# Four products into an unread bank in front of each late TensorE step

## What was changed

A function `keep_busy` waits until the first 14 rows have had their projection added, and then multiplies a bf16 identity by 512 columns of a bf16 weight tile, four times, each into the same bank 7. It is called once at each TensorE tick from 5120 on that has a step, ahead of that step and its waits.

```diff
+            def keep_busy():
+
+                done(pe, "e_added", B - 2)
+                for k in range(4):
+                    mm(PS[:, 7, :], identb[:, :], wI[:, k % 2, 0:BH], True, True)
+
             def beside(at):
                 if at == W_AT["means"]:
                     w_means()
+                if at >= UNIT * (FULL - NG) + HALF * NEXP * 2 and any(at in x for x in PE_STEPS):
+                    keep_busy()
                 if (g := step_at(E_AT, "turn", at)) is not None:
                     e_turn(g)
...
+            PE_STEPS = [E_AT[n] for n in ("turn", "k", "v", "r", "project")] + [F_AT[n] for n in ("turn", "up", "turn2", "down")]
             for at in range(UNIT, LAST_TICK):
```

## The program it belongs to

```python
h = _L0_tok_ref(x, ...)                         # convolution, Fourier transform, layer norm
h = h + _L0_attn_ref(_layernorm(h), ...)        # attention with one head
h = h + _L0_ffn_ref(_layernorm(h), ...)         # attention with 12 heads, MLP, four experts
h = h + _L1_attn_ref(_layernorm(h), ...)        # key, value, receptance; a scan over time; output projection
h = h + _L1_ffn_ref(_layernorm(h), ...)         # layer norm, then:

def bitlinear(x, w, g):
    x_norm = rmsnorm(x, g)
    x_q = activation_quant(x_norm)
    w_q = weight_quant(w)
    return jnp.einsum('bsd,od->bso', x_q, w_q)
h = bitlinear(x, w_in, g_in)                    # 192 -> 1024
up, gate = jnp.split(h, 2, axis=-1)
return bitlinear(jax.nn.silu(gate) * up, w_out, g_out)   # 512 -> 192
```

## The kernel as it stood

| | |
|---|---|
| median of 3 runs | 706.63 us (704.9 to 706.79) |
| the profiled execution's own time | 706.43 us |
| its span | 704.6 us |
| TensorE busy | 625.7 us (89%), 4198 products |
| VectorE, ScalarE, GpSimd busy | 475.8, 379.5, 239.0 us |
| mean granted TensorE clock | 0.962 |

### One profiled run, no edit

The page is one execution under the profiler, slowest core; times in us unless marked ns, Lnnn a source line. Parts: engine busy times, 40 slices in busy tenths (PEclk is TensorE's granted clock), DMA queues, the critical chain, the costliest instruction groups (busy, mean ns, idle before and its releaser), DMA issues. The chain is left out here.

```text
span 704.6 us, 13297 instructions
## 1 busy us (share of the span) xinstructions
PE 625.7 (89%) x4198; PEld 541.3 (77%) x4198; DVE 475.8 (68%) x1230; ACT 379.5 (54%) x1026; POOL 239.0 (34%) x443
## 2 busy tenths in 40 slices
PE   2878789879999989999999999999999999999535
PEld 1666579867777767888999988898789888997422
DVE  6799367767777761333384263766878689968896
ACT  3454344468888884444342235426672657385644
POOL 0388675558878764345200010001100100101101
PEclk9999999989999999999999999999999999999965
DMA  5900122100000001300000000000000000000000
GB/s 172 369 1 1 27 44 42 37 16 16 16 17 18 14 9 26 103 0 1 1 1 1 0 1 1 1 0 1 1 0 1 24 2 1 1 1 23 1 23 23
DMA packets 31327, 18.30 MB, mean 26 GB/s; under 512 B 24682, under 2 KB 29480, under 8 KB 30888
## 3 DMA queue, kind: packets, MB, share of 16 engines
q1 hardware_dynamic: 31272, 17.61, 8.8%
HBM read 16.03 MB, written 1.57 MB: 25 GB/s over the span
## 5 line engine op out<-in xcount | busy, mean ns | idle before, releaser
L588 PE MATMUL PS<-WD,G 128*128 128x192 f32 x960 | 165.2, 327 | 0.0
L588 PE MATMUL PS<-X,WU 128*128 128x512 f32 (+1 forms) x720 | 153.4, 365 | 3.4 <-ACT G L1195 1.4
L588 PEld LDWEIGHTS PS<-WD,G 128*128 128x128 f32 x960 | 155.7, 190 | 1.0
L1195 ACT ACTIVATE G<-PS,cols 128x512 f32<-128x512 f32 (+1 forms) x144 | 88.2, 617 | 113.5 <-PE PS L588 111.9
L588 PEld LDWEIGHTS PS<-X,WU 128*128 128x128 f32 x720 | 120.1, 188 | 28.0 <-ACT G L1195 4.1
L1165 ACT ACTIVATE E<-PS,nmC 128x128 f32<-128x128 f32 x192 | 67.5, 400 | 4.4 <-DVE nmC L1585 4.4
L2174 POOL TENSOR_TENSOR E<-E,rdC 128x512 f32<-128x512 f32 x48 | 49.1, 1041 | 23.8 <-DVE rdC L1598 20.6
L2259 POOL TENSOR_SCALAR rsF<-rsF 128x1 f32<-128x1 f32 x16 | 4.0, 248 | 145.6 <-ACT q2F L1320 145.6
L1375 DVE SCALAR_TENSOR_TENSOR cv<-x,cols,cv 128x512 f32<-128x512 f32 x80 | 48.1, 674 | 7.0 <-ACT cv L1054 7.0
L1165 ACT ACTIVATION_READ_ACCUMULATOR E<-PS,nmC 128x1 f32 x192 | 46.1, 240 | 0.0
L1375 DVE SCALAR_TENSOR_TENSOR H<-PS,comb,H 128x192 f32<-128x192 f32 x64 | 23.7, 408 | 31.9 <-PE PS L588 31.5
(11 more groups left out here) (268 smaller groups left out, 1340.5 us busy)
## 6 DMA issues: line engine op xcount, KB each, us to landing
raw<-in_w_ffn SPq DMA_DIRECT2D x32, 120.0 KB, 2.6
WD<-in_w_ffn SPq DMA_DIRECT2D x1, 2880.0 KB, 15.0
x<-in_x0b SPq DMA_DIRECT2D x1, 1572.0 KB, 6.5
rows<-in_rows SPq DMA_DIRECT2D x1, 1314.0 KB, 9.6
out<-H SPq DMA_DIRECT2D x3, 384.0 KB, 2.6
MIX<-in_w_in SPq DMA_DIRECT2D x1, 1024.0 KB, 5.0
x<-in_x1b SPq DMA_DIRECT2D x1, 786.0 KB, 8.2
x<-in_x0a SPq DMA_DIRECT2D x1, 524.0 KB, 3.9
```

The lines of the kernel that those rows point to most:

```text
L588: return nc.tensor.matmul(o, l, r, start=start, stop=stop, **kw)
L1195: act.activation(q["G"][:, m, 0:size * T], up_bank(m)[:, 0:size * T], ACT.Gelu, bias=cols[:, HB + w * HCH + m:HB + w * HCH + m + 1]).then_ ...
```

## Expected

Behind the last expert product no single engine was taken to set the pace: TensorE, ScalarE and VectorE wait in turn. Terms +1.9 - 0.5 + 1.2 - 0.3 = +2.3 us, plus 1.5 us, gave 710.5 us, range 705.0 to 716.0.

## Measured

Slower: a run takes 0.57% more time than it did.

The changed kernel takes 709.88 us (median of 7 runs, 709.07 to 712.22) against 706.63 us before (median of 7). The ratio is 1.0057, with a 95% interval of 1.004 to 1.0074: slower by about 4 us. The profiled execution took 709.35 us, its span is 707.6 us.

What follows compares the result with a forecast made beforehand.

Steps and rivals of the forecast that it cites:

- A group costs 0.86 us at 2.4 GHz and 1.71 us at 1.2 GHz: Each added group of four products on TensorE was taken to delay the next step by 0.86 or 1.71 us.
- The value product comes 1.9 us later: Key to value: four groups in front cost 3.4 us, less 1.6 from a faster key product, so values come 1.9 us later.
- The projection gains 0.5 us: At the output projection: about 1.4 us gained by the high clock, less 0.9 us for the group.
- The lump of 1.5 us: Added to the sum for groups that still run at 1.2 GHz in the longer gaps: 1.5 us.
- The last up product comes 1.2 us later: Before the last up product five groups add 4.3 us; high clock and old waits return about 3.1, leaving 1.2 us.
- The end gains 0.3 us: At the end of the kernel, 0.3 us was to be gained at the high clock.
- The way in which the time would have come out lower: Groups fall into existing waits, clock stays up, nearly 5 us come back: about 702 us; chance of faster 0.14.

## Looking back

### Why the direction was right, and which terms were not

The forecast was a slowdown to 710.5 us; measured were 709.88 us, by the ratio about 4 us more than before.

**The main cause** of the slowdown is that TensorE takes its products in order, so that a group of four holds back a step whose inputs are there already. With the groups kept only in front of 11 steps for which TensorE had waited anyway, the kernel took 704.73 us, which cannot be told from before (0.9997, interval 0.998 to 1.0013). With groups only in front of the other 13 steps it took 714.41 us (1.0113). The extra products as such cost nothing that shows: with 28 more of them in the long waits the kernel took 708.92 us, no more than the 709.88 us without these 28. The Trainium skill says the same of the order, in "TensorE: Matmul & The Clock Gate", section "The mechanism", on what overlaps: products begin and end in program order. The trace agrees: the output projection of the last two rows began 1.70 us after the group in front of it (679.57 and 677.87 us), although its input was complete at 677.70 us.

Term by term, counted from the start of row 11's up products, the last step of TensorE ahead of the first group:

- **A group costs 0.86 us at 2.4 GHz and 1.71 us at 1.2 GHz.** Right: 0.86 us (660.10 to 660.96) and 1.70 us (677.87 to 679.57). The same page of the Trainium skill, in the section "Wait — 56ns, not 53.3ns?", measures 215.7 ns from start to start for 512 columns at the high clock; four of these are 0.86 us, an estimate that this trace bears out.
- **The value product comes 1.9 us later**, four groups less the gain of a faster key product. Right in its terms, 0.3 us too high: ScalarE's copy of it came 1.61 us later, with the key product at 1.71 instead of 3.30 us.
- **The projection gains 0.5 us**, 1.4 us by the clock less 0.9 us for its group. This step failed. It assumed 2.4 GHz, but the clock had fallen in a wait of 3.57 us just before: the group held it back by 1.70 us, the product still took 2.76 us, and VectorE's add moved by another 1.59 us (3.20 - 1.61) the wrong way. With that one group taken out, the add came 1.60 us sooner; with the waits ahead filled by more products, the clock stayed up, the projection took 1.46 us and the add came 1.94 us sooner. So both the group and the clock behind it are shown. The lump of 1.5 us for groups at 1.2 GHz in the longer gaps names this mechanism and covers most of this miss of 2.1 us, but was laid on no step.
- **Not priced: row 11's down product.** Two more groups stand between the projection and that product, and VectorE adds it ahead of the scales of the last two rows. VectorE waited 0.74 us for it, where it had not waited, which put another 0.82 us on the path.
- **The last up product comes 1.2 us later.** Mis-sized a little: 0.76 us (4.02 to 4.78). The faster up product of row 14 gave back 0.63 us (its tanh starts 1.30 us after it instead of 1.93), and from that tanh to the last one the groups cost 1.39 us.
- **The end gains 0.3 us.** Right in kind: 0.46 us (4.78 to 4.32).

The forecast sum was 3.8 us with the lump; the steps measured add up to 1.61 + 1.59 + 0.82 + 0.76 - 0.46 = 4.32 us. That the two lie so close is in part luck: the projection was missed by 2.1 us and row 11's down product by 0.8 us in one direction, and the lump and two terms set 0.3 and 0.4 us too high made up for most of it. The way in which the time would have come out lower, groups that fall into waits with the clock up, held for 11 of the 24 groups only, and even alone these gave no gain in time that can be measured.

### What to carry to other kernels

Products that keep TensorE's clock up belong where TensorE waits, and should be shorter than the wait at the low clock too; a group in front of a step that is ready holds that step back by its full length, here 0.86 us at the high clock and 1.70 us at the low. What of it reaches the end depends on the steps behind: with the group in front of the projection alone taken out, the projection was added 1.60 us sooner and the end came 0.8 us sooner. Price such a change wait by wait on the path: the granted clock rose from 0.50 to about 1.00 at the end of this kernel while the kernel became 0.57% slower. Where a fall of the clock is moved out of one step, look where it lands next, since it may be another step of the path.

### What was not expected of the hardware

The place where the clock falls is not fixed by the program. In the same untouched code, row 11's up products took 1.02 us in four of the six profiles and 1.87 us in two, and over seven runs of the one changed kernel the mean granted clock lay between 0.973 and 0.983. And TensorE's busy time in a stretch does not tell the clock. With groups in the waits only, it stayed at 1.2 GHz from 670 to 680 us while TensorE was busy for 7.98 of 10 us; in the changed kernel it was granted 0.83 there with 5.13 us busy. Part of that difference is the clock's own doing, since the same work is busy for longer at the low clock (a group of four lasts 1.91 us instead of 1.03): the two stretches hold 29 and 26 products. The lines are from the timeline and the stretches of the kernel with groups in the waits only:

```profile
653.11 1.87 PE L588 MATMUL PS<-wI,qTF 128*128 128x512 bf16 x4 [0.34 <-DVE yF L1384]
```

```profile
670.00:680.00 10.00, 7.98 (x29) 5.10 (x28) 9.54 (x20) 1.98 (x4) 1.26 (x4) 0.50 0.00 1
```

Why the clock stood low in the one and not in the other stays open.
